# Two-layer decoder: the first layer's gated experts as products of rounded halves, with gates three steps ahead

## The edit

In C, the weights come in each round into space of stage A's masked values, once that stage is done; GpSimd splits them during B into a rounded half (first round only) and a residual half. Each of the three 4-byte products of a step becomes three matmuls of halves. ScalarE writes the input's rounded half, VectorE its residual; ScalarE rounds the hidden values and GpSimd makes their residual, and the down product comes three steps behind the gates instead of two. The 8-bit attention's input is scaled and shifted by ScalarE from X, in place of GpSimd's normalisation and VectorE's scaling. The split of the first expert's weights goes from B to C, that of the second from C to D. GpSimd sets the padding of stage A's values again in F, for the next round.

```diff
-TURN_LAG = 7
+TURN_LAG, C_LAG = 7, 3
+VS_AT = (64, 72)
-_place("C", 4, "C", 1, "T")
-_place("C", 5, "C", 1, "gate")
-_place("C", 5, "C", 1, "rank")
-_place("C", 6, "C", 1, "gate2")
-_place("C", 9, "C", 1, "gateT")
-_place("C", 14, "C", 0, "Y")
-_place("C", 16, "D", 0, "xq")
-_place("C", 17, "D", 0, "T")
-_place("C", 18, "D", 0, "Q")
-_place("C", 19, "D", 0, "K")
-_place("C", 20, "D", 0, "V")
-_place("C", 26, "C", 1, "Y")
+for _i, *_p in ((2, 1, "T"), (3, 1, "gate"), (4, 1, "rank"), (6, 1, "gate2"), (8, 1, "gateT"), (14, 0, "Y")):
+    _place("C", _i, "C", *_p)
+for _i, _p in ((17, "xq"), (19, "T"), (20, "Q"), (22, "K"), (24, "V")):
+    _place("C", _i, "D", 0, _p)
+_place("C", 22 + C_LAG + 2, "C", 1, "Y")
-EARLY_SPLITS = {"B": (11, 12), "C": (11, 13)}
+EARLY_SPLITS = {"C": (10, 12), "D": (60, 64)}
...
                 for rnd in range(ROUNDS):
                     rs = rounds[rnd]
+                    sp.wait_ge(rs["a_pv"], SLOTS * NG)
+                    for dst, src in ((raw0[:, 0:EM], c_g), (raw1[:, 0:EM], c_u), (raw0[:, EM:EM + LOWD], c_d[:, 0:LOWD]),
+                                     (raw1[:, EM:EM + DM - LOWD], c_d[:, LOWD:DM])):
+                        sp.dma_start(dst, src).then_inc(ld_C, 16)
... TensorE, C
+                    pe.wait_ge(rs["c_w"], len(c_parts))
...
-                            mm(bank[i % 2][:], wCg[:, m * P:m * P + P], xnT[:, s, :], start=True,
-                               stop=True).then_inc(rs["c_g"], 1)
+                            at = slice(m * P, m * P + P)
+                            mm(bank[i % 2][:], wCg[:, at], xTh[:, s, :], start=True, stop=False)
+                            mm(bank[i % 2][:], wCg[:, at], xTl[:, s, :], start=False, stop=False)
+                            mm(bank[i % 2][:], wCg_l[:, at], xTh[:, s, :], start=False, stop=True).then_inc(rs["c_g"], 1)
... the up product (wCu, wCu_l) in the same way
-                        j = i - 2
+                        j = i - C_LAG
                         if 0 <= j < SLOTS * MT0:
                             s, m = j // MT0, j % MT0
-                            pe.wait_ge(rs["c_hid"], j + 1)
+                            pe.wait_ge(rs["c_lo"], j + 1)
...
-                            mm(bank[6][:], wCd[:, m, :], hid0[:, j % 3, :], start=(m == 0),
+                            wh = wCd[:, m * D:m * D + D]
+                            mm(bank[6][:], wh, hh[:, j % 3, :], start=(m == 0), stop=False)
+                            mm(bank[6][:], wh, hl[:, j % 3, :], start=False, stop=False)
+                            mm(bank[6][:], wCd_l(m), hh[:, j % 3, :], start=False,
                                stop=(m == MT0 - 1)).then_inc(rs["c_y"], 1)
... ScalarE
+                        elif name == "xq":
+                            act.wait_ge(rs["xn_ready"], ln_no("D", s) + 1)
+                            if s:
+                                act.wait_ge(rs["dq_ready"], 3)
+                            for t in range(T):
+                                last = av(xh[:, t * P:t * P + P], X[:, s, t, :], ACT.Identity, bias=nmr[:, s, t:t + 1],
+                                          scale=rstd[:, s, t:t + 1])
+                            last.then_inc(rs["xh_ready"], 1)
...
-                                if stage == "F":
+                                if stage in "CF":
                                     av(xTh[:, s, :], b7[:], ACT.Copy)
...
+                        j = i - 1
+                        if 0 <= j < SLOTS * MT0:
+                            act.wait_ge(rs["c_hid"], j + 1)
+                            if j >= 3:
+                                act.wait_ge(rs["c_y"], j - 2)
+                            av(hh[:, j % 3, :], hid0[j % 3], ACT.Copy).then_inc(rs["c_hi"], 1)
... VectorE: both multiplications of step i in step i; xTl = xnT - xTh also in C
-                            chain(v.tensor_scalar(xh[:], xn[:, s].rearrange("p t d -> p (t d)"), GRID, None, ALU.mult))
                             v.tensor_copy(xq[:], xh[:]).then_inc(rs["xq_ready"], 1)
... GpSimd, B and C
+                        if 0 <= j - 4 < len(c_parts):
+                            hi, raw, lo = c_parts[j - 4]
+                            if j == 4:
+                                pool.wait_ge(ld_C, 64 * (rnd + 1))
+                            if rnd == 0:
+                                chain(g.tensor_scalar(hi, raw, 1.0, 1.0, ALU.mult, ALU.mult))
+                            g.tensor_tensor(lo, raw, hi, ALU.subtract).then_inc(rs["c_w"], 1)
...
-                    norm("D", 0)
+                    for j in range(SLOTS * MT0):
+                        if j == 15:
+                            norm("D", 0)
+                        pool.wait_ge(rs["c_hi"], j + 1)
+                        if j >= 3:
+                            pool.wait_ge(rs["c_y"], j - 2)
+                        g.tensor_tensor(hl[:, j % 3, :], hid0[j % 3], hh[:, j % 3, :], ALU.subtract) \
+                            .then_inc(rs["c_lo"], 1)
```

More of the change, by code:

```diff
@@ L159 @@
 SPLIT_AT = {i: [(w, k) for w in SPLITS for k in range(2) if SPLITS[w][k] == i] for i in range(8 * E1)}
-STEPS = {"A": 4 * SLOTS * PAIRS + 19, "B": SLOTS * PAIRS + 6, "C": SLOTS * MT0 + 6, "D": 2 * UNITS + 14,
+STEPS = {"A": 4 * SLOTS * PAIRS + 19, "B": SLOTS * PAIRS + 6, "C": SLOTS * MT0 + C_LAG + 4, "D": 2 * UNITS + 14,
          "E": 0, "F": SLOTS * E1 * FT1 + 9}
@@ L290, in decoder @@
         wCgate = small[:, SW["wCgate"]:SW["wCgate"] + E0]
-        wCg = sb("wCg", [P, E0 * M0])
-        wCu = sb("wCu", [P, E0 * M0])
-        wCd = sb("wCd", [P, MT0, D])
+        wCg = sb("wCg", [P, E0 * M0], F32R)
+        wCu = sb("wCu", [P, E0 * M0], F32R)
+        wCd = sb("wCd", [P, MT0 * D], F32R)
         wD = sb("wD", [P, 4 * D], BF16)
@@ L395, in decoder @@
         Vmd = masked_v[:, 0:VMD].bitcast(BF16).rearrange("p (t c) -> p t c", t=T)
-        sb("rest_of_masked_v", [P, T * VSTRIDE - FC])
+        LOW0, LOWD = T * VSTRIDE // 2, 6 * D
+        sb("masked_values", [P, LOW0])
+        weights_low = sb("weights_low", [P, E0 * M0 + LOWD], F32R)
+        sb("rest_of_masked_v", [P, T * VSTRIDE - FC - LOW0 - E0 * M0 - LOWD])
         weights_r3 = sb("weights_r3", [P, FC], F32R)
@@ L417, in decoder @@
         at = carver(shared_acf)
+        at([P, FA], F32)
         sS = at([P, 2, S], F32)
-        tS = at([P, 2, S], F32)
-        hid0 = at([P, 3, S], F32)
         yT = at([P, S], F32)
@@ L445, in decoder @@
         PTb = at([P, 2, 2, S], F32)
+        at = carver(shared_bd)
+        tS = at([P, 2, S], F32)
+        hid0 = [at([P, S], F32) for _ in range(2)]
+        at([P, BD - FC - 5 * S], F32)
+        hid0.append(at([P, S], F32))
         at = carver(shared_bd)
@@ L471, in decoder @@
         QS = carver(weights_r0)([P, NG, S], F32R)
-        split_w = [[at([P, M1], F32R) for _ in range(4)] for at in (carver(weights_r3), carver(weights_r0))]
+        split_w = [[at([P, M1], F32R) for _ in range(4)] for at in (carver(weights_r0), carver(weights_r3))]
         at = carver(weights_r12)
@@ L476, in decoder, with wCd_l @@
         w1h, w1l, w2h, w2l = zip(*split_w)
+        EM, DM = E0 * M0, MT0 * D
+        raw0, raw1 = masked_v[:, LOW0:LOW0 + EM + LOWD], masked_v[:, T * VSTRIDE - FC:T * VSTRIDE]
+        wCg_l, wCu_l = weights_low[:, 0:EM], weights_r3[:, 0:EM]
+        def wCd_l(m):
+            return weights_low[:, EM + m * D:EM + m * D + D] if m * D < LOWD else \
+                weights_r3[:, EM + m * D - LOWD:EM + m * D - LOWD + D]
+        c_parts = [(wCg[:, k:k + EM // 2], raw0[:, k:k + EM // 2], weights_low[:, k:k + EM // 2]) for k in (0, EM // 2)]
+        c_parts += [(wCu[:, k:k + EM // 2], raw1[:, k:k + EM // 2], weights_r3[:, k:k + EM // 2]) for k in (0, EM // 2)]
+        c_parts += [(wCd[:, 0:LOWD], raw0[:, EM:EM + LOWD], weights_low[:, EM:EM + LOWD]),
+                    (wCd[:, LOWD:DM], raw1[:, EM:EM + DM - LOWD], weights_r3[:, EM:EM + DM - LOWD])]
         ld_const, ld_ctx, ld_small, ld_rest = sem("ld_const"), sem("ld_ctx"), sem("ld_small"), sem("ld_rest")
@@ L488, in decoder @@
         cleared = """cstats_ready cn_ready k_ready xq_ready dq_ready pad_ready b_q b_qcs b_s b_tanh b_exp
-            b_causal b_pv b_on b_ot b_otc b_out b_xadd c_g c_gub c_silu c_t c_hid c_y c_yc d_qm d_vm d_s
-            d_ya d_yv d_rin d_exp d_p4 d_pT d_ptc d_pv d_z8 d_zq""".split()
+            b_causal b_pv b_on b_ot b_otc b_out b_xadd c_w c_hi c_lo c_g c_gub c_silu c_t c_hid c_y c_yc d_qm d_vm d_s
+            d_ya d_yv d_rin d_exp d_p4 d_pT d_ptc d_pv d_z8 d_zq xh_ready""".split()
         shared = {n: sem(n) for n in cleared}
@@ L524, in _ @@
                 sp.dma_start(cb[:, CB_HEAD:], const_b[:, CB_HEAD:]).then_inc(ld_rest, 16)
-                for dst, src in ((wCg[:], c_g), (wCu[:], c_u), (wCd[:], c_d)):
-                    sp.dma_start(dst, src).then_inc(ld_C, 16)
                 for rnd in range(ROUNDS):
                     rs = rounds[rnd]
+                    sp.wait_ge(rs["a_pv"], SLOTS * NG)
```

(76 more changed lines are left out.)

## What the kernel has to compute

```python
x = x + L0_attn(layernorm(x))                        # A: causal, 16 heads of 8
x = x + L0_xattn(layernorm(x), ctx, ctx, mask)       # B: rope, tanh cap, 16 heads of 64
x = x + L0_ffn(layernorm(x))                         # C
x = x + L1_attn(layernorm(x))                        # D: everything rounded to a grid of 1/16, 8 bits
x = x + L1_xattn(ctx, ctx, layernorm(x))             # E
x = x + L1_ffn(layernorm(x))                         # F: 16 experts of 512, top 4

# C: E = 8 experts of M = 176, top 2
scores = x @ w_gate
topk_scores, topk_idx = lax.top_k(scores, 2)
gating = sum(one_hot(topk_idx, 8) * softmax(topk_scores)[..., None], axis=-2)
hidden = silu(einsum('bsd,edm->ebsm', x, w_g)) * einsum('bsd,edm->ebsm', x, w_u)
y = einsum('bse,ebsd->bsd', gating, einsum('ebsm,emd->ebsd', hidden, w_d))

# D, its input
xq = clip(round(layernorm(x) * 16), -128, 127) / 16
```

## The kernel as it stood

| | us |
|---|---|
| median of 3 runs | 1409.44 (1409.15 to 1409.65) |
| the profiled execution's own time | 1411.54 |
| its span | 1409.8 |
| PE busy (matmul) | 1237.4 (88%) |
| DVE busy | 964.1 (68%) |
| ACT busy | 787.5 (56%) |
| POOL busy | 636.5 (45%) |
| chain that ended last, shares | PE 60%, POOL 13%, DVE 11%, issue 11%, ACT 4% |

### Profiler output for the unedited kernel

How to read it: one execution, slowest core, us unless ns; L and a number is a source line. 1 busy time by engine, 2 the same in 40 slices (tenths; PEclk the granted TensorE clock), 3 DMA queues, 4 the chain that set the end, 5 groups by cost and what they waited for, 6 DMA issues and landing times.

```text
span 1409.8 us, 22313 instructions
## 1 busy us (share of the span) xinstructions
PE 1237.4 (88%) x6737; PEld 761.8 (54%) x6827; DVE 964.1 (68%) x2613; ACT 787.5 (56%) x1563; POOL 636.5 (45%) x1019
## 2 busy tenths in 40 slices
PE   8899999997776678999889999999977777789997
PEld 3344566643444456777634445665434344567775
DVE  6676544466886667888775765445568866678887
ACT  2654344335986755666535543343368776566664
POOL 3223201104887655656622242011158876565554
PEclk9999999999999998999998999999999989899999
DMA  7000000000000011111100000000000000111111
GB/s 264 1 1 1 1 1 15 1 15 0 2 2 2 1 45 46 45 46 45 48 30 1 2 1 1 1 16 1 16 1 1 2 1 1 53 38 45 50 49 38
DMA packets 18153, 32.81 MB, mean 23 GB/s; under 512 B 1726, under 2 KB 6386, under 8 KB 17906
## 3 DMA queue, kind: packets, MB, share of 16 engines
q1 hardware_dynamic: 18034, 31.38, 7.0%
HBM read 30.32 MB, written 1.05 MB: 22 GB/s over the span
## 4 chain that ended last, share of the span: by engine, by line
PE 60%; POOL 13%; DVE 11%; issue 11%; ACT 4%; POOLq 0%; DVEq 0%; ACTq 0%; another core or an unknown queue 0%
POOL shared_acf L1660 7%; PE low_banks L801 4%; PE low_banks L938 3%; PE low_banks L939 3%; PE low_banks L940 3%; PE bank L773 3%; PE low_banks L852 3%; PE bank L760 2%; PE low_banks L878 2%; PE bank L861 2%; PE low_banks L848 2%; PE low_banks L880 2%; PE low_banks L879 2%; PE bank L823 2%; POOL xn L1603 2%
## 5 line engine op out<-in xcount | busy, mean ns | idle before, releaser
L1660 POOL TENSOR_SCALAR shared_acf<-shared_acf,drin 128x512 bf16<-128x512 f32 x256 | 178.7, 698 | 47.5 <-DVE drin L1506 26.8
L1139 ACT ACTIVATE shared_acf<-shared_bd 128x512 f32<-128x512 int8 x256 | 160.1, 627 | 52.4 <-POOL shared_acf L1660 48.3
L905 PE MATMUL low_banks<-cb,shared_acf 128*128 128x128 bf16 x1024 | 105.6, 229 | 71.0 <-POOL shared_acf L1660 40.8
L905 PEld LDWEIGHTS low_banks<-cb,shared_acf 128*128 128x128 bf16 x1024 | 73.2, 102 | 135.4 <-POOL shared_acf L1660 90.0
L1695 POOL TENSOR_SCALAR hidden_r<-hid_extra 128x512 fp32r<-128x512 f32 x128 | 110.2, 863 | 70.9 <-ACT hid_extra L1151 50.7
L1695 POOL TENSOR_SCALAR hidden_r<-shared_bd 128x512 fp32r<-128x512 f32 x128 | 97.4, 762 | 92.5 <-ACT shared_bd L1151 81.3
L1530 DVE TENSOR_TENSOR hidden_r<-hid_extra,hidden_r 128x512 fp32r<-128x512 f32 x128 | 101.2, 805 | 43.1 <-POOL hidden_r L1695 43.0
L938 PE MATMUL low_banks<-hidden_r,weights_r 128*128 128x512 f32 x256 | 105.9, 414 | 27.8 <-DVE hidden_r L1530 14.4
L1422 DVE CUSTOM_DVE_ANT_0 low_banks<-low_banks,cb 128x128 f32<-128x128 f32 (+3 forms) x256 | 118.7, 518 | 15.9 <-PE low_banks L720 15.6
L1498 DVE COPY shared_bd<-low_banks 128x512 bf16<-128x512 bf16 x256 | 105.5, 415 | 28.0 <-PE low_banks L905 25.3
L1530 DVE TENSOR_TENSOR hidden_r<-shared_bd,hidden_r 128x512 fp32r<-128x512 f32 x128 | 91.5, 715 | 22.0 <-POOL hidden_r L1695 22.0
(11 more groups left out here) (267 smaller groups left out, 3236.5 us busy)
## 6 DMA issues: line engine op xcount, KB each, us to landing
w1F<-in_f_w SPq DMA_DIRECT2D x40, 256.0 KB, 2.7
w2F<-in_f_w SPq DMA_DIRECT2D x40, 256.0 KB, 2.7
X<-in_x SPq DMA_DIRECT2D x4, 256.0 KB, 3.4
wBk<-in_b_wk SPq DMA_DIRECT2D x1, 1024.0 KB, 9.8
out<-shared_acf SPq DMA_DIRECT2D x4, 256.0 KB, 3.2
cb<-in_const_b SPq DMA_DIRECT2D x1, 864.0 KB, 14.5
cf<-in_const_f SPq DMA_DIRECT2D x1, 840.0 KB, 12.3
small<-in_w_small SPq DMA_DIRECT2D x1, 709.0 KB
```

What stands on the lines that cost most here:

```text
L905: last = tr(bf_bank(2 + j % 2)[:, k * P:k * P + P], Pb[:, j % 4, k * P:k * P + P], ident_b)
L1139: av(Ed[:, j % 4, :], y8[:, j % 4, :], ACT.Exp, scale=1.0 / GRID, accum_out=dsum[:, j % 4:j % 4 + 1]).then_inc(rs["d_exp"], 1)
L1660: g.tensor_scalar(Pb[:, j % 4, :], Ed[:, j % 4, :], drin[:, j % 4:j % 4 + 1], 8.0, ALU.mult, ALU.add).then_inc(rs["d_p4"], 1)
```

## Timing with the edit

The edit hardly moved the run time (-0.41%).

The kernel after takes 1403.28 us (median of 15 runs, 1400.37 to 1407.22) against 1408.97 us before on the same chips: ratio 0.9959, 95% interval 0.995 to 0.9968. It is 5.7 us faster, where 17 us had been forecast; 1403.28 us lies above the range of 1385 to 1400 us.

What follows compares the result with a forecast made beforehand. TensorE was taken to set the pace in the gated-expert stage. 22 us saved over 44 steps, less 4.5 us given back, made 17.5 us less: 1392 us predicted, 8 in 10 between 1385 and 1400 us.

Steps and rivals of the forecast that it cites:

- The steps: Gated-expert stage: each step falls from 2.79 to 2.29 us, 22 us less over 44 steps.
- If the other engines keep up. They should: Gated-expert stage: the other engines' chain, an estimated 4.8 us, stays under the 6.9 us that the longer lag allows.
- its rival: Gated-expert stage: ScalarE and GpSimd chain, stretched by contention and gate pieces, paces steps at 2.85 us; about 1416 us; slower: 0.05.
- The bare chain at the stage's end: Gated-expert stage's end: last first multiplication to copy of the sum goes from 3.37 to 4.4 us, 2 us over both rounds.
- The weight split moved into the 8-bit attention: 8-bit attention: added ScalarE and VectorE passes for two tensors cost at most 1.4 us a round, partly hidden, 1.5 us in all.
- The small terms: Around the gated-expert stage: input's residue and copy about 1 us; GpSimd's weight splitting and ScalarE's 8-bit input given no cost.
- The input's residue and copy ahead of the stage: Before the gated-expert stage: the residue of the input and its extra copy cost about 1 us.
- The weight splitting on GpSimd: Cross attention: splitting the gated experts' weights fits the several us that GpSimd idles in each step.
- The changed making of its input: 8-bit attention: making the 8-bit input by ScalarE takes about as much as it frees.

## Review

### Why the prediction had the direction right and the size wrong

**Main cause.** The change shortened the 44 steps of the gated-expert stage nearly as forecast, but the kernel gained only 5.7 us, 12 us less than forecast. Most of that went into two waits in in-order queues, which the forecast had at nothing or too small: TensorE idled 3.0 us in each round of the gated-expert stage for the gates of sample 1, and VectorE stood 2.9 us in each round of the 8-bit attention for ScalarE's half of a weight split. Moving the turning of those gates (their transposition by TensorE) two steps later, and VectorE's half of the split two steps later, and nothing else, brought the kernel from 1401.67 us to 1393.3 us on one chip, 14.2 us below the kernel before. That is 8.4 us of the 12; about 3 us of the forecast gain are still missing with both, and the gates still cost 1.47 and 0.73 us of waiting a round there.

**The steps: right.** The claim was that a plain 4-byte product, 0.86 us, becomes three matmuls of halves of 0.23 us, and that a step falls from 2.79 to 2.29 us. It measured 2.32 us, 20.7 us over 44 steps for the 22 us forecast. The Trainium skill, "FP8 and Floating Point Precision", section "TensorE Precision Notes", says that true FP32 takes four passes through the array; the trace agrees, as 0.86 us is about four times the 0.22 us that a bf16 product of the same size stood from its successor.

**"If the other engines keep up. They should": the step that failed.** The forecast added the lengths of VectorE's, ScalarE's and GpSimd's regular work per step and compared the sum with a step. Its sum has no term for the one-off pieces in the same queues. The gates of sample 1 need an exp between silus, which costs ScalarE two table loads (1.28 us each) and VectorE a wait of 1.96 us, and a chain of small VectorE instructions of 3.3 us. The kernel before had the same loads and nearly the same chain, and TensorE did not wait for them at the turning: its gates were ready 22.7 us after the stage's first product, and TensorE came to turn them at 28.9 us. After the change they were ready at 23.5 us, and TensorE was free to turn them at 20.6 us, as nine of the shorter steps had gone by instead of ten of the longer. So TensorE idled 3.0 us, and then the granted clock was at its lower level, 1.2 GHz, which made the work behind the wait 1.65 us longer. That is 4.65 us a round, 9.3 us in all. The forecast did name the gate pieces and contention, but in its rival, as something that paces every step at 2.85 us; that did not come about, the undisturbed step took 2.32 us. With the turning at step 10 the stage fell from 62.9 and 62.4 us to 60.4 us in both rounds, with a wait of 1.47 us and one of 0.73 us and no fall of the clock. How much of the wait is due to the shorter step and how much to the turning's one step less was not tested apart.

**The same gates also collided with new work.** Two VectorE instructions on 32 columns, 0.18 and 0.19 us before, took 0.57 and 1.09 us, each ending with a subtraction of GpSimd that the change had added. The Trainium skill, "SBUF — State Buffer", section "Who interferes with whom", says that a VectorE instruction with two SBUF inputs contends with a GpSimd instruction that reads SBUF, over a shared port pair that is an exclusive lock; the trace agrees with it, as both instructions have two SBUF inputs. It made VectorE's chain for the gates 1.3 us longer. No run took GpSimd's subtraction away alone, so its share of the wait is read from the trace and not tested.

**The bare chain at the stage's end: mis-sized.** The time from the last first multiplication to the copy of the sum was forecast to go from 3.37 to 4.4 us and went to 5.21 us: 1.8 us a round and not 1.0. The forecast's own two new links, a copy of 0.6 us and a subtraction of 1.25 us, make 1.85 us; it took 1.0 us for them without a reason. They measured 2.04 us with their handovers.

**The weight split moved into the 8-bit attention: mis-sized, for a reason that was not seen.** It was put at 1.5 us in all, by the length of its passes. It cost 2.6 us in each round, 5.2 us in all. Both engines had the split at the same step number, but VectorE was further on in time there and stood 2.89 us for ScalarE's half, with the copies that TensorE needs behind it; TensorE idled 2.44 us and then had a lower granted clock (0.55 on the mean over 2 us). VectorE's half two steps later cut the loss to 0.7 and 0.8 us; narrowed to 8 of 512 columns in the old place it was still 1.3 us. So the order of the queues made up most of it.

**The small terms held, as far as they can be read.** The input's residue and copy ahead of the stage were put at 1 us: the cross attention grew 0.4 us in each round, 0.9 us in all. The weight splitting on GpSimd came into that stage and another split left it, and no run parts the three. The early units of the 8-bit attention (of 128 exps in a round) came 1.9 us sooner, counted from the first, and 2.2 us of that in the first round and 0.6 us in the second were given back by unit 42. The changed making of its input is a likely reason for the gain, but no run put it back.

**The sum as it was.** For both rounds: 20.7 us gained; 9.3 us lost at the gates, 3.7 us at the ends of the stage, 5.2 us at the split, 0.9 us ahead of the stage. That leaves 1.6 us; the profiled execution gained 7.9 us. Of the other 6.3 us, 3.2 us lie in the gated-expert stage itself, half of them in the third step of each round, which fell from 3.64 to 2.39 us: a wait of 0.6 us for VectorE's second multiplication is gone, and the first down product comes a step later. The attention's other gains and losses cancel over the two rounds. The last 3.1 us lie in the first stage, the second expert stage and what follows it, whose code in this stretch hardly changed. The 1.2 us of the first stage are no gain of the change: in a second profiled execution of the same kernel it took 151.9 us and not 150.2. Where the others come from stays open.

### What to carry to other kernels

When the bottleneck engine's step gets shorter, look at the one-off pieces in every other engine's queue as well as at the regular work per step: what was hidden in N old steps needs more new ones, and their places have to move with it. Two halves of a job at the same step number are not at the same time; look up in the trace which engine gets there first, and put the half that waits later. When a stage loses time to a wait, check whether moving the piece removes the backlog or only passes it to another consumer, as it did here when VectorE's part of the gates was moved a step later too: TensorE then waited 2.19 us for ScalarE, and ScalarE for VectorE.

### What the runs showed of the hardware that was not expected

- Idle stretches of TensorE of 3.0 us and 2.19 us in the gated-expert stage, and of 2.44 us in the 8-bit attention, were each followed by a stretch at the lower granted clock, in the first two with matmuls 0.42 us apart and not 0.23; one of 1.47 us was not. So a wait of 3.0 us cost 4.65 us. The length of the last idle stretch does not decide it alone: at the end of the gated-expert stage TensorE idled 0.95 us and 1.18 us in the kernel after and 0.96 us and 1.18 us with the turning two steps later, and the granted clock behind it was 0.50 in the one (325 to 327 us) and 1.00 in the other (323 to 325 us).
- An ACT_TABLE_LOAD took 1.28 us, and the exp behind it started 0.02 us after its end. The Trainium skill, "ScalarE: Activation LUTs", section "What ACT_TABLE_LOAD costs", gives about 1283 ns for the load, which the trace agrees with, and a drain of about 1380 ns beside it, which does not show as a gap in these rows.
- VectorE instructions on 128 x 32 elements took 0.57 and 1.09 us beside a GpSimd subtraction and 0.18 and 0.19 us without one, three to six times as long. Both read two SBUF tensors. A reciprocal on 128 x 4 elements with one input, between the two and beside the second subtraction, took 0.18 us in both kernels.
